# Mixture of experts after graph attention: the expert stage in phases of two pairs, with a ring of 16 slots

**Trace summary.** How to read it: one execution, slowest core, us unless ns; L and a number is a source line. 1 busy time by engine, 2 the same in 40 slices (tenths; PEclk the granted TensorE clock), 3 DMA queues, 4 the chain that set the end, 5 groups by cost and what they waited for, 6 DMA issues and landing times.

```text
span 509.5 us, 17349 instructions
## 1 busy us (share of the span) xinstructions
PE 464.8 (91%) x5434; PEld 388.3 (76%) x5435; DVE 409.0 (80%) x1226; ACT 328.1 (64%) x784; POOL 249.7 (49%) x301
## 2 busy tenths in 40 slices
PE   6765899999999999999999999999899999999930
PEld 4543799999989999999999999977566666666620
DVE  3887759899999999999999999776677777777726
ACT  3787666666667666676766666621677777777820
POOL 5785105254372643726346273443366666656630
PEclk9999999999999999999999999999999999999985
DMA  8900686664837548455371609531233323322119
GB/s 339 242 9 0 247 326 233 254 198 188 323 124 288 178 204 284 141 225 168 131 269 46 252 21 402 192 113 42 60 79 79 80 72 78 79 74 67 25 44 359
DMA packets 30473, 83.22 MB, mean 163 GB/s; under 512 B 6415, under 2 KB 21616, under 8 KB 25700
## 3 DMA queue, kind: packets, MB, share of 16 engines
q1 hardware_dynamic: 24004, 74.96, 43.0%
q0 software_dynamic: 4320, 6.89, 4.1%
q10 hardware_dynamic: 2112, 0.90, 0.8%
HBM read 72.01 MB, written 12.74 MB: 166 GB/s over the span
## 4 chain that ended last, share of the span: by engine, by line
PE 63%; DVE 13%; issue 9%; POOL 7%; DMA 3%; ACT 2%; SPq 1%; DVEq 0%; POOLq 0%; ACTq 0%
PE score L646 16%; PE acc L799 7%; PE acc L664 6%; PE acc L668 6%; PE acc L666 6%; PE score L643 5%; PE score L792 3%; DVE plo L1116 3%; POOL yt L568 3%; DVE big L1063 3%; PE score L819 2%; PE route L819 2%; POOL w_sb L485 2%; PE score L808 2%; DVE x_sb L1356 1%
## 5 line engine op out<-in xcount | busy, mean ns | idle before, releaser
L646 PE MATMUL score<-big 128*128 (+1 forms) x1014 | 157.1, 273 | 0.0
L920 ACT ACTIVATE p<-score 128x512 f32<-128x512 f32 x169 | 101.1, 598 | 73.9 <-PE score L646 55.2
L1116 DVE TENSOR_TENSOR plo<-p,phi 128x512 f16<-128x512 f32 x169 | 120.1, 719 | 13.6 <-ACT phi L921 11.0
L664 PE MATMUL acc<-fx,phi 128*128 128x129 f16 x676 | 124.4, 220 | 2.0 <-DVE plo L1116 2.0
L668 PE MATMUL acc<-fx,plo 128*128 128x129 f16 x676 | 124.8, 222 | 0.0
L666 PE MATMUL acc<-fx,phi 128*128 128x128 f16 x676 | 124.2, 220 | 0.0
L568 POOL DMA_INDIRECT yt<-big x83 | 80.5, 970 | 61.0 <-issue 39.3
L921 ACT ACTIVATE phi<-score 128x512 f16<-128x512 f32 x169 | 100.7, 596 | 0.0
L643 PE MATMUL score<-idm,big 128*128 128x128 bf16 x676 | 92.8, 219 | 0.5 <-DVE big L1063 0.5
L646 PEld LDWEIGHTS score<-big 128*128 128x128 f16 x1014 | 84.9, 98 | 3.8
L534 POOL DMA_INDIRECT xs<-pay,posi x52 | 66.7, 1282 | 26.1 <-DVE posi L1208 14.0
(11 more groups left out here) (163 smaller groups left out, 876.7 us busy)
## 6 DMA issues: line engine op xcount, KB each, us to landing
big<-adj_in SPq DMA_DIRECT2D x26, 1664.0 KB, 7.4
w_sb<-w_in SPq DMA_DIRECT2D x8, 1032.0 KB, 9.9
big<-xs SPq DMA_DIRECT2D x146, 32.5 KB
big<-w_in SPq DMA_DIRECT2D x1, 3328.0 KB, 10.3
xs<-padrow SPq DMA_DIRECT2D x1, 2080.0 KB, 19.7
w_sb<-yt SPq DMA_DIRECT2D x4, 512.0 KB, 5.3
big<-w_in SPq DMA_DIRECT2D x1, 1664.0 KB, 12.1
big<-w_in SPq DMA_DIRECT2D x2, 768.0 KB, 16.0
```

Source lines behind the costliest of these rows:

```text
L646: last = mm(o, qk[:, a, cols], qk[:, c, ds(b * 256, 256)], start=False, stop=(n == 2 and j == 1), skip_group_check=True)
L664: mm(acc[odd][:, i, 0:D + 1], phi[:, r, w], fx[:, t, D:FXC], start=(t == 0 and i == 0), stop=False, skip_group_check=True)
L920: A(p32[:, r, :], score[r][:, :], ACT.Exp)
L1116: V.tensor_tensor(plo[:, r, :], p32[:, r, :], phi[:, r, :], ALU.subtract).then_inc(lo_s, 1)
```

**Timings so far.**

| what | value |
|---|---|
| median of three runs | 508.96 us |
| time of the profiled execution | 511.39 us |
| its span | 509.5 us |
| mean granted TensorE clock | 0.983 of full speed |
| busy in the span: TensorE, VectorE, ScalarE, GpSimd | 91%, 80%, 64%, 49% |
| first scatter of an expert tile starts at | 361.22 us |
| last scatter of an expert tile starts at | 490.18 us |
| scatters of expert tiles (line 568) | 83 |

**Reference program.**

```python
x = x + gnn(layernorm(x), adj, Wq, Wk)
xf = layernorm(x)
logits = xf @ Wr + br                            # [3327, 64]
topk_logits, topk_idx = top_k(logits, 2)
gates = softmax(topk_logits, axis=1)
for e in range(64):
    h = relu(xf @ W1[e] + b1[e])                 # W1[e]: 128 x 256
    y = h @ W2[e] + b2[e]                        # W2[e]: 256 x 128
    out = out + combine[:, e:e + 1] * y          # combine: the gates, else 0
x = x + out
```

**Modification.**

- The ring has 16 slots instead of 12. The results (ys) and the relu outputs (ht) move to SBUF that held fx; xt and ht have four buffers instead of two.
- TensorE, ScalarE and VectorE take their steps in twos. TensorE's order is: tile transposes of pairs c+6 and c+7, hidden transposes of c+2 and c+3, hidden products of c+4 and c+5, results of c and c+1.
- VectorE copies W2 of the second half, after each relu. ScalarE no longer does.
- ScalarE issues the second half of every odd pair, eleven pairs ahead, with its rows from a table of their own.
- Before the loop four tiles are transposed, then two hidden products done, two more tiles transposed, and so on.

```diff
@@ -31,7 +31,7 @@
-RING = 12
+RING = 16
@@ -158,20 +159,20 @@
-        xt = p32f[:, 0:2 * P].rearrange("p (s n) -> p s n", s=2)
+        xt = p32f[:, 0:4 * P].rearrange("p (s n) -> p s n", s=4)
...
-        hc = p32f[:, 2 * P:6 * P].rearrange("p (s h n) -> p s h n", s=2, h=2)
-        ht = p32f[:, 6 * P:10 * P].rearrange("p (s h n) -> p s h n", s=2, h=2)
-        w1b = [p32f[:, (10 + 2 * s) * P:(12 + 2 * s) * P] for s in range(3)]
-        w1b.append(plo[:, 2:4, :].rearrange("p r n -> p (r n)").bitcast(fp32)[:, 0:HID])
+        hc = p32f[:, 4 * P:8 * P].rearrange("p (s h n) -> p s h n", s=2, h=2)
+        w1b = [p32f[:, (8 + 2 * s) * P:(10 + 2 * s) * P] for s in range(4)]
+        ht = fx_all[:, 2 * FXC + 2 * RING * D:2 * FXC + 2 * RING * D + 16 * P].bitcast(fp32).rearrange("p (s h n) -> p s h n", s=4, h=2)
...
-        ys = rings[:, RING * ROW:RING * (ROW + D)].rearrange("p (s n) -> p s n", s=RING)
+        ys = fx_all[:, 2 * FXC:2 * FXC + 2 * RING * D].bitcast(fp32).rearrange("p (s n) -> p s n", s=RING)
@@ -304,9 +306,14 @@
         def expert_pairs(eng, turn):
...
-            with eng.Fori(1, TURNS) as it:
+            with eng.Fori(1, TURNS - 1) as it:
...
+            turn(TURNS - 1, RING)
...
+        def exists(it, c):
+            return not isinstance(it, int) or it * RING + c < FPAIRS
@@ -408,7 +415,7 @@
-                    for s in range(1 if c % 4 == 3 else 2):
+                    for s in range(1 if c % 2 else 2):
@@ -796,9 +803,9 @@
             def transpose_hidden(it, c):
@@ -816,44 +823,51 @@
-            transpose_pair(0, 0)
-            stay_awake(*idle, 9)
-            transpose_pair(0, 1)
...
+            def phase(stage, it, c, ahead, *arg):
+                for d in range(ahead, ahead + 2):
+                    if exists(it, c + d):
+                        stage(it + (c + d) // RING, (c + d) % RING, *[a(c + d) for a in arg])
...
+            for c in range(4):
+                transpose_pair(0, c)
+                if c < 3:
+                    stay_awake(*idle, 8)
...
-            hidden(0, 0, first_of(0))
-            transpose_pair(0, 2)
-            transpose_hidden(0, 0)
-            hidden(0, 1, first_of(1))
+            for c in range(2):
+                hidden(0, c, first_of(c))
+            for c in range(4, 6):
+                transpose_pair(0, c)
+            for c in range(2):
+                transpose_hidden(0, c)
+            for c in range(2, 4):
+                hidden(0, c, first_of(c))
             def pairs_turn(it, n):
...
-                for c in range(n):
-                    if n == RING or c + 3 < n:
-                        transpose_pair(it + (c + 3) // RING, (c + 3) % RING)
-                    if n == RING or c + 1 < n:
-                        transpose_hidden(it + (c + 1) // RING, (c + 1) % RING)
-                    if n == RING or c + 2 < n:
-                        hidden(it + (c + 2) // RING, (c + 2) % RING, first_of(c + 2))
-                    results(it, c, first_of(c))
...
+                for c in range(0, n, 2):
+                    phase(transpose_pair, it, c, 6)
+                    phase(transpose_hidden, it, c, 2)
+                    phase(hidden, it, c, 4, first_of)
+                    phase(results, it, c, 0, first_of)
@@ -962,18 +976,11 @@
             def pair_in(it, c):
...
-                act.wait_ge(hp_s, it * RING + (c + 1))
-                A(xt[:, c % 2, :], xtp[c % 2][:, 0:P], ACT.Copy).then_inc(xt_s, 1)
+                if not isinstance(it, int) or it * RING + c >= 4:
+                    act.wait_ge(hp_s, it * RING + (c - 1))
+                A(xt[:, c % 4, :], xtp[c % 2][:, 0:P], ACT.Copy).then_inc(xt_s, 1)
             def copy_hidden(it, c):
@@ -982,55 +989,56 @@
-            def pick_w2(it, c, second):
-                if not isinstance(it, int) or it * RING + c >= 4:
-                    act.wait_ge(yp_s, it * RING + (c - 1))
-                A(w2b[:, c % 4, :], w2_sb[:, ds(second * HID, HID)], ACT.Copy).then_inc(w2b_s, 1)
...
             def result(it, c):
...
+            def phase(stage, it, c, ahead, *arg):
+                for d in range(ahead, ahead + 2):
+                    if exists(it, c + d):
+                        stage(it + (c + d) // RING, (c + d) % RING, *[a(c + d) for a in arg])
...
-                return load_entries(act, row_regs, it * (2 * RING) + (2 * P + 2 * (c - 1)), XS_ROWS - H)
...
-            def load_second_half(it, c, row):
+            def load_brows(it, c):
+                act.load(row_regs, brows[0:1, ds(it * RING + c, 4)])
+                return held_entries(act, row_regs, XS_ROWS - H)
...
+            def load_second_half(it, c, rows):
...
-                act.dma_start(xg[H:P, c, :], xs[ds(row, H), :]).then_inc(xg_s[c], 16)
...
+                act.dma_start(xg[H:P, c, :], xs[ds(rows[c % 4], H), :]).then_inc(xg_s[c], 16)
...
+            rows = load_brows(0, 0)
...
-            load_second_half(0, 3, early[0])
-            load_second_half(0, 7, early[1])
-            pick_w2(0, 0, second_of(0))
-            pick_w2(0, 1, second_of(1))
-            pair_in(0, 0)
-            pair_in(0, 1)
-            copy_hidden(0, 0)
-            pair_in(0, 2)
-            copy_hidden(0, 1)
+            for c in (1, 3):
+                load_second_half(0, c, rows)
+            rows = load_brows(0, 4)
+            for c in range(4):
+                pair_in(0, c)
+                if c % 2 == 1:
+                    load_second_half(0, c + 4, rows)
+            rows = load_brows(0, 8)
+            for c in range(2):
+                copy_hidden(0, c)
+            load_second_half(0, 9, rows)
+            for c in range(4, 6):
+                pair_in(0, c)
+            for c in range(2, 4):
+                copy_hidden(0, c)
             def pairs_turn(it, n):
...
-                for c in range(n):
-                    if n == RING or c + 3 < n:
-                        pair_in(it + (c + 3) // RING, (c + 3) % RING)
-                    if n == RING or c + 2 < n:
-                        pick_w2(it + (c + 2) // RING, (c + 2) % RING, second_of(c + 2))
...
-                        if c % 4 == 2 and (n == RING or c + 9 < n):
...
-                        if c % 4 == 3 and (n == RING or c + 8 < n):
-                            load_second_half(it + (c + 8) // RING, (c + 8) % RING, row)
-                        copy_hidden(it + (c + 2) // RING, (c + 2) % RING)
-                    result(it, c)
...
+                for c in range(0, n, 2):
+                    phase(pair_in, it, c, 6)
+                    phase(copy_hidden, it, c, 4)
+                    phase(result, it, c, 0)
+                    if exists(it, c + 11):
+                        load_second_half(it + (c + 11) // RING, (c + 11) % RING, rows)
+                    if c % 4 == 0 and exists(it, c + 13):
+                        rows[:] = load_brows(it, c + 12)
@@ -1286,12 +1294,14 @@
+            dve.wait_ge(w2_in_s, 7 * 16)
             def pick_w1(it, c, second):
@@ -1299,23 +1309,30 @@
+            def pick_w2(it, c, second):
+                if not isinstance(it, int) or it * RING + c >= 4:
+                    dve.wait_ge(yp_s, it * RING + (c - 1))
+                V.tensor_copy(w2b[:, c % 4, :], w2_sb[:, ds(second * HID, HID)]).then_inc(w2b_s, 1)
...
             def relu(it, c, experts):
...
-                dve.wait_ge(yp_s, it * RING + (c + 1))
+                if not isinstance(it, int) or it * RING + c >= 4:
+                    dve.wait_ge(yp_s, it * RING + (c - 1))
@@ -1324,24 +1341,31 @@
-            relu(0, 0, of_pair(0))
+            for c in range(3, 6):
+                pick_w1(0, c, second_of(c))
+            for c in range(2):
+                relu(0, c, of_pair(c))
+                pick_w2(0, c, second_of(c))
...
             def pairs_turn(it, n):
...
-                for c in range(n):
-                    if n == RING or c + 3 < n:
-                        pick_w1(it + (c + 3) // RING, (c + 3) % RING, second_of(c + 3))
-                    if n == RING or c + 1 < n:
-                        relu(it + (c + 1) // RING, (c + 1) % RING, of_pair(c + 1))
...
+                for c in range(0, n, 2):
+                    for d in (6, 7):
+                        if exists(it, c + d):
+                            pick_w1(it + (c + d) // RING, (c + d) % RING, second_of(c + d))
+                    for d in (2, 3):
+                        if exists(it, c + d):
+                            relu(it + (c + d) // RING, (c + d) % RING, of_pair(c + d))
+                            pick_w2(it + (c + d) // RING, (c + d) % RING, second_of(c + d))
```

More of the change, by code:

```diff
@@ L65, in gnn_moe_program @@
         x_sb = sb("x_sb", [P, TILES, D], fp32)
-        fx = sb("fx", [P, TILES, FXC], fp16)
+        fx_all = sb("fx", [P, TILES * FXC], fp16)
+        fx = fx_all.rearrange("p (t n) -> p t n", t=TILES)
         w1_sb = sb("w1_sb", [P, N_EXP * W1C], fp32)
@@ L160, in gnn_moe_program @@
         tv = sb("tv", [P, 2, 4], fp32)
```

(141 more changed lines are left out.)

**Outcome.** Run time went down by 1.2%.

The changed kernel took 503.19 us (median of four runs, 502.04 to 506.27) against 509.38 us of the kernel before in its four runs: ratio 0.988, interval 0.9844 to 0.9916, faster by 6.2 us. The forecast was 506.5 us.

What follows compares the result with a forecast made beforehand. VectorE was taken to bound the expert pairs at about 1.50 us each: 5 us gained over 83 pairs, 4 us lost at the start, 1 to 2 us regained at the end, net some 2.5 us, so 506.5 us (500.5 to 512.5).

Steps and rivals of the forecast that it cites:

- With two pairs to a phase TensorE needs about 1.34 us for a pair: TensorE, expert pairs: weight-loader gaps of 0.17 us come once in two pairs, so 1.51 - 0.17 = 1.34 us a pair.
- VectorE sets about 1.50 us a pair, a gain of 5 us: VectorE, expert pairs: about 1.40 us of overlapped work plus remaining idle time; 83 pairs gain 0.06 us each, 5 us.
- The stands of the kernel before: VectorE's idle time before copies: 10.4 us over some 64 pairs, 0.16 us a pair, put down to register loads.
- If overlap hides the loads, 1.42 us a pair and about 500 us: Faster rival, VectorE in the expert pairs: hidden register loads give 1.42 us a pair, about 500 us; no separate chance given.
- VectorE becomes the next limit: VectorE, expert pairs: busy 1.14 us a pair, a second copy of 0.33 us makes 1.47, about 1.40 with overlap.
- ScalarE loses the W2 copy, 0.27 us: ScalarE, expert pairs: it no longer copies the second weights, which was read as 0.27 us.
- 4 us for the later start: Start of the expert stage: the first result waits for eight loaded tiles instead of four, a loss of 4 us.
- 1 to 2 us back at the end: End of the expert stage: the last pairs lack the early stages, which gets back 1 to 2 us.

**Why the prediction came near, and which term was mis-sized.**

Forecast 506.5 us, measured 503.19 us: the direction and the range held, the gain was 6.2 us where 2.5 us were foreseen. The main cause of the measured gain is that TensorE finishes a pair in 1.41 us instead of 1.57 us. It has two parts.

The first part is evener steps. With the order of one pair at a time alone put back into the changed kernel it took 506.42 us, ratio 0.9926 to the kernel before (0.9899 to 0.9952), and its scatters were 1.486 us apart instead of 1.573. Some 2.5 us of that also came with the W2 copies (and the register loads for them) alone taken from ScalarE in the kernel before: 508.0 us, ratio 0.9951.

The second part is the phases: they took the undisturbed step from 1.50 to 1.345 us and brought the pace from 1.486 to 1.411 us. In the profiled executions the last scatter came 5.5 us earlier by them (486.63 to 481.13 us). By the ratios, 0.9926 and 0.988, they give somewhat less than half of the gain; as the two intervals overlap a little, that share is a rough one.

- *With two pairs to a phase TensorE needs about 1.34 us for a pair.* Right: the undisturbed step is 2.69 us for two pairs, 1.345 us, and 1.50 us with one pair at a time. The two gaps of 0.17 us on the weight loader stand once in two pairs. The Trainium skill, TensorEngine Tiling (Array Packing), section Key Properties, says that changing the tiling mode drains TensorE; the trace agrees in that the gaps stand just between the products of 128 and those of 64 columns of weights.
- *VectorE sets about 1.50 us a pair, a gain of 5 us.* This is the step that failed. To 1.14 us of busy time, from pieces that stood apart, it added a second copy of 0.33 us. Back to back, VectorE does two pairs in 2.48 us (435.00 to 437.48 us), 1.24 us each, since its operations overlap at their ends and the copies take 0.30 us. With the stands before the copies, 9.6 us over some 64 pairs or 0.15 us, that is 1.39 us. In the profiled executions the pace was worth 13.3 us, not 5. (The stands of the kernel before were mis-summed as well: 10.4 us belong to 48 of some 64 copies, the others had 1.8 us, together 0.19 us a pair and not 0.16.)
- *If overlap hides the loads, 1.42 us a pair and about 500 us.* The pace came out as in this rival, but not for its reason: the stands for the loads are still there, and the time was 503.19 us.
- *VectorE becomes the next limit.* Half right. In the changed kernel about every fourth step of two pairs is longer, 2.94 to 3.39 us instead of 2.69. With VectorE's loads of registers left out most of these long steps were gone, but two waits for the loading of a tile, of 0.8 and 1.4 us, and a later start took the gain back: 503.39 us. With the W2 copies back on ScalarE it took 499.97 us, which is not clear of the changed kernel's own spread. VectorE's 1.39 us and TensorE's 1.345 us lie close together, and GpSimd's 1.28 us, the usual shortest distance between two scatters, just below.
- *ScalarE loses the W2 copy, 0.27 us.* The line was misread, in the description of the kernel before too: line 976 brings in the tile, the W2 copy is line 988 and took 0.415 us. The sum gave this relief no worth. In the order of the kernel before it had some, the 2.5 us above; in the changed order none was seen.
- *4 us for the later start.* The size is right: the first scatter came 4.2 us later. No run isolates the reason. Four other kernels that begin in nearly the same way had it 3.4 to 6.0 us later than the kernel before, so the closeness is in part luck.
- *1 to 2 us back at the end.* Hardly seen: over the last ten scatters the distance fell from 1.587 to 1.473 us in the kernel before and from 1.426 to 1.299 us in the changed one, 1.1 and 1.3 us for ten. The mean of 1.411 contains this already.
- What I did not foresee: the long steps of the kernel before. It averaged 1.57 us with an undisturbed step of 1.50 us, and I took the average as TensorE's own. With look-ahead of six, one pair at a time and the rest of the change, the steps were 1.50 us, even where VectorE stood 0.80 us for its register loads.

What makes the long steps of the kernel before stays open: leaving out VectorE's loads (510.07 us), TensorE's loads (510.48 us) or ScalarE's loads and DMA issues (511.98 us, disturbed by late tiles) did not even them out. Shown is that the ring of 16, the deeper order, the four buffers and the moved W2 copies together do; the copies alone do not (steps of 1.49 to 1.90 us), and which of the others is needed was not tried.

**What to carry to other kernels.**

When an engine is busy without a gap, look at its distance from step to step: the usual shortest step is what its own order of work costs, and the mean less that is what waits add. Each is gained in another way: here the first by fewer changes of the kind of product, the second by the deeper order with more buffers. The busy time of an engine in pieces overstates what it needs back to back: here 1.14 + 0.33 us became 1.24 us. An order several steps ahead has a price once, at the start (the first result came 4.2 us later here), so it pays only in a long loop.

**What the runs showed of the hardware.**

- A VectorE copy of 128x8 fp32 took 198 ns and one of 128x256 took 301 ns: cutting the columns to a thirty-second saved a third.
- In the changed kernel VectorE stood 0.6 to 0.9 us before its next copy once in four pairs, where it loads eight registers; with the loads left out the stand was gone.
- GpSimd's scatters took 0.970 us in the kernel before and 0.986 us in the changed one, with twice as many VectorE copies, single ones up to 1.34 us. The Trainium skill, SBUF — State Buffer, section SBUF: two separate sides, says that a fp32 copy from SBUF to SBUF on VectorE can lock GpSimd out of a shared port while it writes descriptors. A mean of 0.016 us a scatter is 1.3 us over 83, so if that is the reason here, it is small; with the W2 copies back on ScalarE the mean was 1.000 us, which speaks against it.
